# Sharing out the layer norm between ScalarE and GpSimd, and separate buffers for the rows of the last tiles

**Profiler page.** One profiled execution on the slowest core, in us unless ns is written; L12 is line 12 of the kernel. 1 busy time (PEld: TensorE's weight loads), 2 busy tenths in 40 slices (PEclk: granted clock), 3 DMA queues, 4 the chain that ended last, 5 costly groups with the idle time before them and its releaser, 6 DMA issues.

```text
span 525.1 us, 13882 instructions
## 1 busy us (share of the span) xinstructions
PE 506.6 (96%) x4982; PEld 449.4 (86%) x4982; DVE 269.5 (51%) x559; ACT 259.9 (49%) x486; POOL 238.7 (45%) x191
## 2 busy tenths in 40 slices
PE   8899989999999999999999999999999999999992
PEld 7678779999899999999999999999999998888881
DVE  6679955455444444544444445444454544444440
ACT  4957755444344444444444444444444444444540
POOL 3504224444436353635363535454454546555533
PEclk9999999999999999999999999999999999999997
DMA  9994887999979888998898989898999756555543
GB/s 284 433 315 108 270 287 165 265 245 253 216 155 217 162 229 139 190 216 204 157 195 202 199 160 204 193 210 161 182 198 189 134 117 124 89 85 82 87 68 64
DMA packets 93058, 97.86 MB, mean 186 GB/s; under 512 B 41456, under 2 KB 72048, under 8 KB 92912
## 3 DMA queue, kind: packets, MB, share of 16 engines
q1 hardware_dynamic: 74912, 69.48, 52.5%
q0 software_dynamic: 18080, 27.45, 32.4%
HBM read 70.26 MB, written 22.45 MB: 177 GB/s over the span
## 4 chain that ended last, share of the span: by engine, by line
PE 88%; DVE 6%; issue 1%; DMA 1%; ACT 1%; POOL 1%; DVEq 0%; ACTq 0%; POOLq 0%
PE bank L789 34%; PE bank L816 11%; PE bank L818 11%; PE bank L817 11%; PE bank L705 6%; PE bank L768 6%; PE bank L708 3%; PE bank L717 2%; PE bank L759 2%; DMA x_sorted<-xn_table,list 1%; PE bank L622 1%; DVE onehot_r L988 1%; PE bank L632 0%; POOL x_sorted L401 0%; DVE onehot_v L991 0%
## 5 line engine op out<-in xcount | busy, mean ns | idle before, releaser
L789 PE MATMUL bank<-xT_split,w1s 128*128 128x256 bf16 x1632 | 184.4, 273 | 0.2 <-issue 0.2
L589 ACT ACTIVATE gelu<-bank 128x512 f32<-128x512 f32 x136 | 81.2, 597 | 205.7 <-PE bank L789 205.5
L789 PEld LDWEIGHTS bank<-xT_split,w1s 128*128 x1632 | 159.3, 98 | 18.7 <-issue 0.3
L1070 DVE TENSOR_TENSOR gelu_lo<-gelu,gelu_hi 128x512 bf16<-128x512 f32 x136 | 94.2, 692 | 122.2 <-ACT gelu_hi L590 122.2
L401 POOL DMA_INDIRECT x_sorted<-xn_table,list x74 | 88.4, 1195 | 145.8 <-DVE gate L1045 118.9
L816 PE MATMUL bank<-w2s,gelu_hi 128*128 x544 | 148.3, 273 | 0.0
L818 PE MATMUL bank<-w2s,gelu_lo 128*128 x544 | 148.3, 273 | 0.0
L817 PE MATMUL bank<-w2s,gelu_hi 128*128 x544 | 148.3, 273 | 0.0
L426 POOL DMA_INDIRECT out<-y,list x68 | 111.8, 1644 | 54.1 <-DMA out<-attn_rows 27.3
L590 ACT ACTIVATE gelu_hi<-bank 128x512 bf16<-128x512 f32 x136 | 80.6, 592 | 0.0
L1092 DVE TENSOR_SCALAR y<-bank,gate 128x256 f32<-128x256 f32 x68 | 32.6, 481 | 70.6 <-PE bank L818 61.2
(11 more groups left out here) (130 smaller groups left out, 464.7 us busy)
## 6 DMA issues: line engine op xcount, KB each, us to landing
toeplitz<-z_reversed SPq DMA_DIRECT2D x32, 1024.0 KB
w_stage<-w1T SPq DMA_DIRECT2D x16, 512.0 KB, 5.0
w_stage<-w2T SPq DMA_DIRECT2D x16, 512.0 KB, 5.9
x_normed<-x SPq DMA_DIRECT2D x8, 512.0 KB, 7.0
xn_table<-x_normed SPq DMA_DIRECT2D x8, 512.0 KB, 13.0
out<-attn_rows POOLq DMA_DIRECT2D x16, 256.0 KB
x_sorted<-xn_table,list POOLq DMA_INDIRECT x74, 6.3
xT_split<-x_halves SPq DMA_TRANSPOSE x68
```

Source lines behind the costliest of these rows:

```text
L589: nc.scalar.activation(act[:, q % 2, :], ps_h[q][:, :], ACT.Gelu)
L789: ins = nc.tensor.matmul(o, w1s[:, e, wl, k, c * P:(c + 1) * P], xT[:, n % 2, xl, k, :], start=(k == 0 and wl + xl == 0), stop=(k == KD - ...
L1070: nc.vector.tensor_tensor(gl[:, 2 * q:2 * q + 2, :].rearrange("p c n -> p (c n)"), act[:, q % 2, :], gh[:, 2 * q:2 * q + 2, :].rearrange(" ...
```

**Starting point.**

| what | us |
|---|---|
| median of the timed runs | 526.32 |
| profiled execution, its own time | 526.96 |
| its span | 525.1 |
| TensorE busy in the span | 506.6 (96%) |
| VectorE / ScalarE / GpSimd busy | 269.5 / 259.9 / 238.7 |
| 7.0 to 30.0: TensorE / VectorE / ScalarE / GpSimd busy | 19.99 / 15.13 / 18.74 / 10.82 |
| 30.11 to 55.7: chain of waits | on VectorE, routing and one-hot tables |
| 62.38 to 68.70: chain of waits | first gather of sorted rows lands |
| 71.1 to 493.6 (422.5 us): TensorE busy | 421.86 |
| 493.6 to 515.0 (21.4 us): TensorE busy | 21.28 |
| 515.0 to 525.1 (10.1 us): TensorE busy | 0.00 |

**Reference program.**

```python
xn = _layernorm(x, axis=-1)                      # x: 4 x 1024 x 256, no scale or shift
x = x + _L0_attn_ref(xn, W_A, W_V, W_O, b_O) + _L0_ffn_ref(xn, router_w, w1, w2)

# _L0_attn_ref: 16 heads of 16; one softmax over the sequence per head, used as a causal filter
z = softmax(einsum('bse,he->bsh', x, W_A) * SCALING, axis=1)
roll = transpose(z)[:, :, (i - j) % S] * tril
v = einsum('bse,fe->bsf', x, W_V)
out = einsum('bhij,bjhd->bihd', roll, v)         # causal convolution of each head
return einsum('bse,fe->bsf', out, W_O) + b_O

# _L0_ffn_ref: 8 experts of 1024 hidden units, the best 2 of each token
probs = softmax(x @ router_w.T); vals, idx = top_k(probs, 2)
for eid in range(8):
    w = sum(where(idx == eid, vals, 0))
    out = out + w[:, None] * (gelu(x_flat @ w1[eid].T) @ w2[eid].T)
```

**Patch.** GpSimd normalises tiles 1 to 3 of each group in groups 1 to 6 (ScalarE tile 0); groups 0 and 7 stay shared two and two. ScalarE copies all 16 turned pairs. The waits on either follow. The rows of tiles above 32 get two buffers of their own, `x_sorted2`, laid over the Toeplitz tables; their gather waits for the last convolution (tiles 33 and 34) or for the gates and the low halves two tiles before (from tile 35 on), in place of those one tile before.

```diff
+        xs2 = sb("x_sorted2", [P, 2, 2, ROW], F32, [cursor[0]])
         tz = sb("toeplitz", [P, 2, HG, 2, S], BF16)
...
+        def by_act(t):
+            return t % B < (2 if t // B in (0, NJ - 1) else 1)
+        def normed_wait(eng, n):
+            act_has = sum(by_act(t) for t in range(n))
+            eng.wait_ge(xn_done, act_has)
+            if n > act_has:
+                eng.wait_ge(xnp_done, n - act_has)
...
         def rows_of(n):
+            if n > MAYBE:
+                return xs2[:, n % 2]
             return xs1 if n == 1 else xs
...
-                for t in range(B * g + 2, B * (g + 1)):      # GpSimd
-                    norm(t)
+                for t in range(B * g, B * (g + 1)):
+                    if not by_act(t):
+                        norm(t)
...
             def next_rows(n):
                 if n == 2:
                     pool.wait_ge(gate_done, 1)
                     pool.wait_ge(xtp_done, 1)
-                else:
+                elif n <= MAYBE:
                     pool.wait_ge(gate_done, n)
                     pool.wait_ge(xlo_done, n)
+                elif n <= MAYBE + 2:
+                    pool.wait_ge(conv_done, NU)
+                else:
+                    pool.wait_ge(gate_done, n - 1)
+                    pool.wait_ge(xlo_done, n - 1)
                 gather(n)
...
             def turned_in(i):                                # ScalarE
-                if i % 8 == 7:
-                    return
                 a.wait_ge(tp_done, i + 1)
...
-                for t in range(B * g, B * g + 2):            # ScalarE
-                    norm(t)
+                for t in range(B * g, B * (g + 1)):
+                    if by_act(t):
+                        norm(t)
...
-            def turned_in(i):                                # VectorE
-                v.wait_ge(tp_done, i + 1)
-                nc.vector.tensor_copy(xnT[:, i, :], ps_t[i % 4][:, :]).then_inc(evac_dve, 1)
...
-                if t == 3 * NJ - 1:
-                    turned_in(7)
...
-            turned_in(NPAIR - 1)
```

More of the change, by code:

```diff
@@ L207, in build @@
         T_in = sems("T_in0 T_in1")
+        g2_in = sems("g2_in0 g2_in1")
         xT_in = sems("xT_in0 xT_in1")
@@ L211, in build @@
             "consts_done zpad_done stats_done aggr_done std_done rstd_done coef_done xn_done xnp_done")
-        tp_done, evac_act, evac_dve, lg_done, lgT_done, lgt_done, lgA_done, lgB_done, whi_done, wlo_done = sems(
-            "tp_done evac_act evac_dve lg_done lgT_done lgt_done lgA_done lgB_done whi_done wlo_done")
+        tp_done, evac_done, lg_done, lgT_done, lgt_done, lgA_done, lgB_done, whi_done, wlo_done = sems(
+            "tp_done evac_done lg_done lgT_done lgt_done lgA_done lgB_done whi_done wlo_done")
         vmm_done, vhi_done, vneg_done, vlo_done = sems("vmm_done vhi_done vneg_done vlo_done")
@@ L224, in build @@
             "g8_done gate_done conv_done convlo_done aoevac_done aotp_done aoT_done wo_done at_done")
-        def evac_wait(eng, i):
-            if i % 8 == 7:
-                eng.wait_ge(evac_dve, i // 8 + 1)
-            else:
-                eng.wait_ge(evac_act, i - i // 8 + 1)
+        def by_act(t):
[5 more added lines that the diff above has]
+                eng.wait_ge(xnp_done, n - act_has)
         def w_piece(place, q):
@@ L262, in rows_of @@
         def rows_of(n):
+            if n > MAYBE:
+                return xs2[:, n % 2]
             return xs1 if n == 1 else xs
         def rows_wait(eng, n):
-            eng.wait_ge(*((g1_in, 32) if n == 1 else (g_in, 32 * max(n, 1))))
+            if n > MAYBE:
+                eng.wait_ge(g2_in[n % 2], 32 * ((n - MAYBE + 1) // 2))
+            elif n == 1:
+                eng.wait_ge(g1_in, 32)
+            else:
+                eng.wait_ge(g_in, 32 * max(n, 1))
         def added_in(u):
@@ L315, in _ @@
             for g in range(NJ):
-                sp.wait_ge(xn_done, 2 * (g + 1))
-                sp.wait_ge(xnp_done, 2 * (g + 1))
+                normed_wait(sp, B * (g + 1))
                 sp.dma_start(xn_g[g, :, :, 0:D], xw[:, B * g:B * (g + 1), :]).then_inc(xn_out, 16)
@@ L403, in gather @@
                         in_offset=bass.IndirectOffsetOnAxis(ap=idt[:, 2 * n + m:2 * n + m + 1], axis=0),
-                    ).then_inc(g1_in if n == 1 else g_in, 16)
+                    ).then_inc(g2_in[n % 2] if n > MAYBE else g1_in if n == 1 else g_in, 16)
             def next_rows(n):
@@ L437, in landed @@
                 if n + 3 < NTILE:
-                    pool.wait_ge(g_in, 32 * (n + 3))
+                    rows_wait(pool, n + 3)
             def add_rows(n, b, j):
@@ L474, in turned_in @@
             def turned_in(i):
-                if i % 8 == 7:
-                    return
                 a.wait_ge(tp_done, i + 1)
-                nc.scalar.activation(xnT[:, i, :], ps_t[i % 4][:, :], ACT.Copy).then_inc(evac_act, 1)
+                nc.scalar.activation(xnT[:, i, :], ps_t[i % 4][:, :], ACT.Copy).then_inc(evac_done, 1)
             def logits_out(h):
@@ L525, in x_hi @@
                         a.wait_ge(xT_in[(n - 1) % 2], 32 * ((n - 1) // 2))
-                    nc.scalar.activation(xh[:, :, 0, :], xs[:, :, 0:D], ACT.Copy).then_inc(xhi_done, 1)
+                    nc.scalar.activation(xh[:, :, 0, :], rows_of(n)[:, :, 0:D], ACT.Copy).then_inc(xhi_done, 1)
             a.wait_ge(consts_done, 1)
@@ L612, in turn @@
             def turn(i):
[L614 to L617, removed]
+                normed_wait(pe, 2 * i + 2)
                 if i >= 4:
-                    evac_wait(pe, i - 4)
+                    pe.wait_ge(evac_done, i - 3)
                 for t in range(2):
@@ L626, in logits @@
             def logits(g):
-                evac_wait(pe, 2 * g)
-                evac_wait(pe, 2 * g + 1)
+                pe.wait_ge(evac_done, 2 * g + 2)
                 for k in range(KD):
@@ L1032, in x_lo @@
                 else:
-                    nc.vector.tensor_tensor(xh[:, :, 1, :], xs[:, :, 0:D], xh[:, :, 0, :],
+                    nc.vector.tensor_tensor(xh[:, :, 1, :], rows_of(n)[:, :, 0:D], xh[:, :, 0, :],
                                             ALU.subtract).then_inc(xlo_done, 1)
```

**Effect.** The edit hardly moved the run time (-0.42%).

| | before | after |
|---|---|---|
| median, us (nine runs each) | 526.42 (525.31 to 527.52) | 524.61 (523.31 to 526.02) |
| ratio to before, 95% interval | 1 | 0.9958 [0.9946, 0.9970] |
| span of the profiled execution | 525.1 | 523.0 |
| 7 to 30 us: ScalarE / GpSimd / VectorE busy | 18.74 / 10.82 / 15.13 | 16.95 / 14.10 / 14.43 |

The kernel is 1.8 us (medians) to 2.2 us (ratio) faster; 2.9 us was forecast.

What follows compares the result with a forecast made beforehand. The prediction held that TensorE does not set the pace at either end, with ScalarE the fullest engine in head groups 2 to 6. Head 1.4 plus tail 1.5 gave 2.9 us, so 523.4 us, range 521.6 to 525.3.

Steps and rivals of the forecast that it cites:

- The tail, forecast 1.5 us earlier: End of kernel: GpSimd's gather for a never-run tile finishes earlier, so the last scatter starts near 515.7, 1.5 us earlier.
- Landing stays as it is: End of kernel, behind the last scatter's start: no change expected in the time the landing takes.
- The head, forecast 1.4 us earlier: Start of kernel: ScalarE sheds 3.3 us of normalisations, gains two 0.54 us copies; last logits copy some 1.4 us earlier.
- The shift should reach the end: After the head: one chain, then TensorE busy almost without a gap to 515 us, so the 1.4 us arrives at the end.
- The slower way: Head: GpSimd falls behind VectorE, holding up turned pairs; head loses 3 us, tail returns 1.5, 527.9 us; chance of slower 0.05.

Runs made afterwards that it cites:

- the head half of the change alone: Kernel before with only GpSimd normalising three of four tiles in groups 1 to 6 and ScalarE copying all turned pairs: 526.41 us, ratio 0.9988.
- the tail half alone: Kernel before with only the new buffers and earlier gathers for rows of tiles above 32; norm and copies as before: 526.20 us, ratio 0.9983.

**Why the prediction was nearly right, and where it was not.**

The kernel became 1.8 to 2.2 us faster (526.42 to 524.61 us, ratio 0.9958 [0.9946, 0.9970]). The forecast was 2.9 us, 523.4 us, with a range of 521.6 to 525.3. The main cause is two savings of about 1.55 us each. At the head, VectorE no longer stops to copy a turned pair (0.93 us), and one normalisation less stands ahead of a square root on ScalarE (0.50 us). At the tail, the last scatter no longer queues behind a gather that no tile uses (1.55 us). A part of both is given back.

**The tail, forecast 1.5 us earlier: right.** GpSimd works in the order of its program, and ahead of the last two scatters stood the gather of rows for a tile that never runs, which waited for VectorE's work in the last tile. The last scatter started 1.83 us after its data were ready; with the change it is 0.28 us, 1.55 us less. Leaving out that one gather from the kernel before, with nothing else changed, gives the same 0.28 us and a kernel at 0.9973 [0.9965, 0.9982] of the time. So it is the order in GpSimd's queue, and the new buffers only are the means by which the gather may go earlier.

**"Landing stays as it is": missed by a little.** From the start of the last scatter to the end of the span the three traces with the gather still in front took 7.75 to 7.85 us, and the five without it 7.96 to 8.60 (mean 8.19, or 8.09 without the 8.60, which is from an unusually long execution). So 0.3 to 0.4 us of the 1.55 comes back. Why stays open.

**The head, forecast 1.4 us earlier: the size holds from an equal start, but not the sum behind it.** The prediction took ScalarE's load as what sets the pace: six normalisations taken from it, two copies of turned pairs given to it. The chain of waits before ran on TensorE until 17.98 us: first 60 matmuls without a use, then eight more between the turned pairs; and from there over VectorE's copy of turned pair 7. In three traces with the old sharing of the head the last logits copy came 18.39 us after the end of these 60 matmuls, each time; with the new sharing 16.83, 16.84 and 16.84 us, when they ended at 10.89 us or later. The new head is thus 1.55 us shorter. Of this, 0.50 us is one normalisation that no longer stands ahead of the square root of group 4. The larger part, 0.93 us, is the copy of pair 7, for which VectorE had waited 0.22 us and which took it 0.69; the prediction had entered the copies as a cost alone. That its sum came near 1.55 is in part luck. These shares are read from the traces; no run moves the copies alone.

The 60 matmuls themselves ended between 9.97 and 11.30 us from execution to execution. In the two traces that are set side by side they ended 0.83 us later after the change, so that only 0.73 us was to be seen. The Trainium skill (TensorE: Matmul & The Clock Gate, Part 1: The HAM clock gate) says that the gate's window runs freely and does not start with the kernel, so that the point at which the clock rises differs between runs. The traces agree as far as they go: the same 60 matmuls took 8.32 to 9.65 us.

**"The shift should reach the end": the step that failed.** The prediction let the whole gain of the head arrive at the end of the kernel. The shift does pass through the long middle untouched (442.70 and 442.71 us). But just ahead of it TensorE waits some 1.8 us for the first gather. Behind that wait the granted clock fell, in some executions, from 1.00 to 0.50 (2.4 to 1.2 GHz) for a few us, and the stretch from the first gather to the first GELU took 13.1 to 13.3 us in place of 11.7 to 12.0. With the head half of the change alone, five executions of twelve had the low mean clock that goes with this (0.990 or 0.991), and took 1.6 us longer than the other seven; that half brought only 0.6 us (ratio 0.9988). Of the kernel before, four of forty-two executions had a mean clock of 0.991 or less; of the changed kernel, two of nine had 0.992, the lowest of the nine, and were its two longest. A trace of it with 40 matmuls at the start in place of 60 shows the fall, and that execution too had 0.992. With 14 matmuls put into that wait, in the head half alone and in the whole change, none of thirteen executions was under 0.993. The head half then brought 1.1 us (ratio 0.9979, which is 0.6 to 1.7 us by its interval), and the changed kernel came to 0.9944 [0.9929, 0.9959], near the 0.9945 that was forecast for it without them. That the fall eats part of the head's gain is shown in the traces with the fall; that it is all of the head's shortfall is not shown. Its share of the shortfall in the mean is an estimate from these counts and stretches: two of nine times 1.3 us, about 0.3 us.

Together: 1.55 + 1.55, less 0.4 at the landing and 0.3 for the clock, is 2.4 us, against the 1.8 to 2.2 that were measured with an interval of 1.6 to 2.8. Why the new head meets the fall more often is open. The wait is no longer with the fall than without: 1.8 and 2.1 us in the two traces with it, 1.6 to 1.9 in four without it and without the fill.

**The slower way, GpSimd falling behind with its third tile: did not happen.** It took 1.63 us for three tiles and began each group within 0.6 us of the coefficients. (The 527.9 us put down for it is 527.8 by its own terms, 526.32 + 3 - 1.5.)

**What to carry to other kernels.**

Look at what stands in an engine's queue ahead of the last useful instruction: work for an iteration that never comes can hold it, and moving or dropping it can be worth most of its wait: here 1.55 us at the last scatter for one gather, and 1.4 us in the time when that gather alone was left out. When a stage is to be shortened, follow the chain of waits to its start before counting any engine's load; here it began with matmuls that do nothing, and their end moves by more than half of the gain between two executions, so compare stretches measured from that end and not from the start of the span. When work moves from one engine to another, ask also what the engine that gives it away had held up by it: here the copy given to ScalarE freed 0.93 us on VectorE. And a shift that ends in front of a TensorE wait should be checked for its granted clock in several executions.

**What the runs showed of the hardware.**

- GpSimd normalised three tiles of 128x256 (f32, in place, scale and offset per row) in 1.63 us, 0.54 us each; ScalarE took 1.09 us for two. VectorE's statistics beside them took 0.39 to 0.43 us per tile, as before.
- The granted clock fell to 0.50 (1.2 GHz) behind a TensorE wait of 1.8 us, in the trace of the head half alone, and stayed at 1.00 (2.4 GHz) behind one of 1.9 us, in the trace of the tail half alone: the length of the wait alone doesn't tell.
- In the first us the column of the granted clock reads 1.00 while TensorE passes six to eight matmuls of 128x256 per us, and eleven to twelve later (from 6 us on before the change, from 8 us on after it): the pace shows the slow start, the column doesn't.
